# First batch's score stack loaded after two chunks, its maximum blocks spread over the chunk loop, and the second layer norm in closed form

## The chip, the cores and the metric

One Trainium2 chip, one core. The kernel runs as one program. The number that counts is the device time of an execution in microseconds (us).

## The reference

The input `x` is 4 batches of 1024 tokens of width 128. It is normalised once; attention (8 heads of width 16, low-rank projections) and a mixture of experts (8 experts, top 1, and a shared expert) both read the normalised `xn`; the expert part normalises it a second time, with weight and bias.

```python
xn = _layernorm(x)                       # (x - m) / sqrt(v + 1e-5)
# attention on xn
q, k, v = lowrank(xn, Uq, Vq, bq), lowrank(xn, Uk, Vk, bk), lowrank(xn, Uv, Vv, bv)
attn = softmax(einsum('bqhd,bkhd->bhqk', q, k) / 16 ** 0.5)
out = einsum('bhqk,bkhd->bqhd', attn, v)
# experts on xn
normed = (xn - mean(xn)) * rsqrt(var(xn) + 1e-5) * ln_w + ln_b
logits = normed @ router_w               # 8 experts
top_idx, top_score = argmax(logits), sigmoid(max(logits))
xe = normed * top_score                  # for the token's own expert
routed = silu(xe @ gate_w[e]) * (xe @ up_w[e]) @ down_w[e]
shared = silu(normed @ sh_gate) * (normed @ sh_up) @ sh_down
x = x + out + (xn + routed + shared)
```

## The kernel before

Each engine (TensorE = PE, VectorE = DVE, ScalarE = ACT, GpSimd = POOL, and the queue of SyncE = SP) has an instruction list written out by hand, in order; semaphores connect the lists. The work has four stages.

**Chunk loop.** The 4096 tokens are 8 chunks of 512. For chunk n VectorE takes the moments of x (`bn_stats`, `bn_aggr`, L568 to L573), GpSimd raises variance + eps to the power -0.5 (L376), VectorE writes xn (L577), takes the moments of xn again, GpSimd takes the second root, and VectorE writes the twice normalised z into `ZALL` (L577 with ZALL). TensorE transposes xn (L817), multiplies it by the three projections (L830 for q and k, L832 for v, into PSUM banks 2, 3 and 4 or 5), transposes z (L842) and computes the router's logits (L807). ScalarE copies xn's transpose (L469), writes q and k as fp32 (L483) and as a first bf16 part (L484). VectorE subtracts the first part (L619), ScalarE rounds the rest to the second part (L473), GpSimd subtracts to the third (L401). VectorE adds the bias to v (L622). SP writes the three bf16 parts of q and k to DRAM (L288, 768 KB a chunk, from `PARTS`, which has two buffers), and ScalarE may write a `PARTS` buffer again only when the DMA of two chunks before has landed (`parts_out`, L481).

**Stack and blocks.** The scores use six products of parts. `QS` and `KS` hold, for two batches at a time, the parts stacked over 96 partitions: a slot is 16 partitions by 8 heads by 1024 tokens, 256 KB, read back from DRAM (L274), twelve to a batch. For the softmax maximum every head of every batch is computed in blocks: one 96x128 by 96x512 matmul (L792) into bank 4 or 5, and one maximum over it on VectorE (L631). TensorE's block m waits until VectorE has done block m-2. There are 128 blocks to a batch; the first 80 (`block(None, ...)`) are done ahead of the main loop. The 64th of these ends a group of four heads; `finalize` splits its maxima and TensorE transposes them (the "nm" step, L911).

**Routing.** Logits, one-hot, ranks and row numbers (`DSTI`, L698, which is semaphore `place_done`), a chain on VectorE with two matmuls (L854, L855) in it. Then GpSimd scatters all tokens into expert order in DRAM (`slot_x`), 32 indirect DMAs (L416); `slot_x` is filled with zeros before (L264).

**Shared expert.** 8 chunks of 4 gaps (n = 4c + gap). TensorE: `gate_up` (L864) in gaps 0 and 1, `down` of the chunk before (L873) in gap 2; ScalarE: tanh (L549); VectorE: two operations a half (L711, L712) and the addition to `RES` (L718). `GAP_BLOCKS` says how many blocks stand in each gap. The first two tiles of routed tokens start in gaps `PRE_AT`: a tile is loaded by SP after all 32 scatters have landed (L308), transposed (L899), multiplied (L901) and so on. Then comes the main loop: scores (L931), exp (L527), values (L946), with the blocks of the next group and the other routed tiles between them.

## Time and profile before

| | us |
|---|---|
| median of 3 runs | 662.79 |
| lowest, highest | 662.13, 664.08 |
| the profiled execution | 666.43 |
| its span on the core | 664.7 |
| busy PE, DVE, ACT, POOL | 586.4, 495.3, 373.1, 129.1 |

The span is what the records of one execution cover; 1.7 us of that execution lie outside it. In all views a row of the timeline is: start and duration in us, engine, line, what is written from what, how many instructions, and in brackets the idle time before it with what ended that. A busy TensorE at half clock does half the work: the window rows give the granted clock as a share of 2.4 GHz.

### The profile page before, as it was taken

How to read it: one execution, taken by the hardware profiler on the slowest of the kernel's cores; microseconds unless marked ns; L12 is line 12 of the kernel's file. 1: busy time of each engine (PE TensorE's matmuls, PEld its weight loads, DVE VectorE, ACT ScalarE, POOL GpSimd, SP SyncE). 2: the span in 40 equal slices, each digit the busy share in tenths (PEclk: the TensorE clock that was granted, in tenths of full speed). 3: DMA queues.
4: the chain of work that ended last, by engine and by line, in shares of the span. 5: the costliest groups of instructions: out<-in, count | busy, mean ns of one | idle time of the engine just before them, and what ended most of it. 6: DMA issues, size and time to landing. Idle time of an engine off the chain costs nothing.

```text
span 664.7 us, 10621 instructions
## 1 busy us (share of the span) xinstructions
PE 586.4 (88%) x4002; PEld 254.6 (38%) x4002; DVE 495.3 (75%) x1009; ACT 373.1 (56%) x520; POOL 129.1 (19%) x127
## 2 busy tenths in 40 slices
PE   2736546788889999999999999999999999999996
PEld 1525332334443434443444344344433434333332
DVE  6969537799977787788878787878787878788240
ACT  1535520011226757666666666676666666766896
POOL 6657230774000000000000000000000000057630
PEclk9969666699999999999999999999999999999999
DMA  5969959921000000000165000003720000011130
GB/s 130 156 149 174 156 145 237 170 78 32 9 6 13 17 13 19 13 13 17 30 114 90 15 13 17 17 14 69 117 52 14 13 17 13 15 37 48 51 104 25
DMA packets 49221, 40.40 MB, mean 61 GB/s; under 512 B 6579, under 2 KB 41907, under 8 KB 49171
## 3 DMA queue, kind: packets, MB, share of 16 engines
q1 hardware_dynamic: 47123, 35.50, 27.8%
q0 software_dynamic: 2048, 4.23, 2.5%
q8 instruction: 32, 0.52, 0.3%
q14 instruction: 18, 0.15, 0.1%
...
## 4 chain that ended last, share of the span: by engine, by line
PE 71%; DVE 13%; DMA 5%; ACT 3%; issue 3%; POOL 2%; SPq 1%; ACTq 0%; DVEq 0%
PE PS L946 19%; PE PS L792 18%; PE PS L931 15%; DVE MXP L631 6%; PE PS L901 5%; DMA split_scr<-U 4%; PE PS L896 4%; PE PS L864 3%; PE PS L906 2%; ACT U L527 2%; PE PS L916 1%; DVE U L712 1%; DVE U L711 1%; POOL U L401 1%; DVE U L619 1%
## 5 line engine op out<-in xcount | busy, mean ns | idle before, releaser
L631 DVE TENSOR_REDUCE MXP<-PS 128x1 f32<-128x512 f32 x512 | 336.6, 688 | 94.6 <-PE PS L792 94.1
L527 ACT ACTIVATE U<-PS 128x1024 f32<-128x1024 f32 x256 | 252.2, 1022 | 88.8 <-PE PS L931 82.9
L792 PE MATMUL PS<-KS,QS 96*128 96x512 bf16 x512 | 197.0, 393 | 26.8 <-DVE MXP L631 19.9
L946 PE MATMUL PS<-U 128*32 128x256 f32 x2048 | 159.5, 390 | 0.4 <-ACT U L527 0.4
L931 PE MATMUL PS<-QS,KS 99*128 99x512 bf16 x512 | 151.1, 379 | 1.8 <-ACT U L527 0.9
L792 PEld LDWEIGHTS PS<-KS,QS 96*128 96x128 bf16 x512 | 49.7, 97 | 143.9 <-DVE MXP L631 90.2
L425 POOL COPY U<-VALL 128x544 f32 (+1 forms) x8 | 5.3, 665 | 414.4 <-PE PS L946 414.4
L946 PEld LDWEIGHTS PS<-U 128*32 128x32 f32 x2048 | 42.5, 108 | 79.0 <-issue 73.2
L931 PEld LDWEIGHTS PS<-QS,KS 99*128 99x128 bf16 x512 | 47.6, 98 | 61.1 <-issue 15.0
L549 ACT ACTIVATE U<-PS 128x512 f32<-128x512 f32 x16 | 9.6, 597 | 60.7 <-PE PS L864 60.7
L508 ACT ACTIVATE U<-PS 128x256 f32<-128x256 f32 x41 | 15.7, 383 | 48.7 <-PE PS L906 48.7
L901 PE MATMUL PS<-WGU,U 128*128 x82 | 41.9, 592 | 0.0
L830 PE MATMUL PS<-U,WQKV 128*128 128x512 f32 x32 | 22.6, 844 | 16.1 <-issue 14.4
L416 POOL DMA_INDIRECT slot_x<-ZALL,DSTI x32 | 30.9, 965 | 27.2 <-DVE DSTI L698 17.8
L864 PE MATMUL PS<-XFT,SHGU 128*128 128x512 f32 x64 | 34.2, 662 | 0.0
L442 POOL DMA_INDIRECT ZALL<-slot_y,DSTI x32 | 30.3, 947 | 17.6 <-issue 9.1
L736 DVE RECIPROCAL REC<-PS 128x16 f32<-128x16 f32 x16 | 4.0, 250 | 35.4 <-PE PS L916 35.4
L483 ACT ACTIVATE U<-PS,BQK 128x512 f32<-128x512 f32 x16 | 11.0, 687 | 33.2 <-DMA split_scr<-U 25.0
L896 PE MATMUL PS<-WD,U 128*128 x164 | 29.1, 300 | 0.0
L896 PEld LDWEIGHTS PS<-WD,U 128*128 128x128 f32 x164 | 21.4, 190 | 16.4 <-issue 16.4
L619 DVE TENSOR_TENSOR U<-U 128x1024 f32<-128x1024 f32 x8 | 10.3, 1284 | 22.2 <-ACT U L484 22.2
L817 PE MATMUL PS<-IDF,U 128*128 128x128 f32 x32 | 6.9, 355 | 19.7 <-DVE U L577 17.5
...
## 6 DMA issues: line engine op xcount, KB each, us to landing
...
U<-slot_x SPq DMA_DIRECT2D x43, 65.0 KB, 1.8
...
```

The source lines that it names most:

```text
L416: pool.indirect_dma_start(out=slot_x[:, :], out_offset=bass.IndirectOffsetOnAxis(ap=DSTI[:, t:t + 1], axis=0), in_=ZALL[:, t, :], in_offse ...
L442: pool.indirect_dma_start(out=ZALL[:, t, 0:D], out_offset=None, in_=slot_y[:, :], in_offset=bass.IndirectOffsetOnAxis(ap=DSTI[:, t:t + 1], ...
L527: nc.scalar.activation(PR[:, (v % 2) * 2 + hp], PS[:, 2 * hp:2 * hp + 2, :], ACT.Exp, scale=SCALE).then_inc(p_done, 1)
L619: nc.vector.tensor_tensor(QF[:, q % 2], QF[:, q % 2], PARTS[:, q % 2, :, 0, :], ALU.subtract).then_inc(rest_done, 1)
L631: nc.vector.tensor_reduce(MXP[:, slot, row, j % 2:j % 2 + 1], PS[:, 4 + j % 2, :], AX.X, ALU.max).then_inc(a_max, 1)
L792: mm(PS[:, 4 + kh, :], QS[0:KR, par, head, qt * P:(qt + 1) * P], KS[0:KR, par, head, kh * CH:(kh + 1) * CH], start=True, stop=True).then_i ...
L830: mm(PS[:, 2 + k, :], WQKV[:, k, :], XNT[:, z % 2, :], start=True, stop=True)
L864: last = mm(PS[:, j, :], SHGU[:, j * P:(j + 1) * P], XFT[:, c * CH:(c + 1) * CH], start=True, stop=True)
L896: mm(PS[:, 7, 0:D], HRT[:, 1 - s, i * P:(i + 1) * P], WD[:, expert, i, :], start=(i == 0), stop=(i == IC - 1))
L901: mm(PS[:, 7, :], XET[:, s, :], WGU[:, experts[tile(b, k)], :], start=True, stop=True).then_inc(misc_ps, 1)
L931: last = mm(PS[:, 2 * hp + j, :], KS[0:KM, b % 2, head, kt * P:(kt + 1) * P], QS[0:KM, b % 2, head, qh * CH:(qh + 1) * CH], start=True, st ...
L946: last = mm(PS[j * VM:(j + 1) * VM, 6, q], VST[:, g, kt, j, :], PR[:, (u % 2) * 2 + j // 2, j % 2, q], start=(kt == 0 and part == 0), stop ...
```

## The change

It does six things.

1. The second norm in closed form. With v the variance of x, the variance of xn is v/(v+eps), so z = (x - m) * (v*(1+eps) + eps*eps)^-0.5. The second moments go; one GpSimd power works on 8 numbers a partition in place of two on 4.
2. `QS` and `KS` of batch 0 are loaded in halves of four heads (128 KB, 24 of them): the first half as soon as chunks 0 and 1 are in DRAM, the second half four at a time after the parts of chunks 2, 3 and 4. Batch 0 is 1024 tokens, so chunks 0 and 1 are all of it.
3. Ten blocks in each of the chunk loop's rounds 5 to 8, five before and five after the logits; the twelve of the routing stay; the shared stage has one a gap (28 in all). 80 as before. The two tiles start at gaps 24 and 28.
4. The order inside a round: TensorE takes the projections first; ScalarE evacuates q and k first; v goes to bank 7 alone, because banks 4 and 5 are for the blocks; each chunk's split ends one round earlier.
5. The zero fill of `slot_x` is issued after the last parts, from a row of zeros in `QS`, in 640 pieces of 4472 bytes where there were 5504 of 520. The expert weights and batch 1's stack follow it.
6. The row of ones in `KS` (3 partitions by 16 * 1024) is written by ScalarE (half) and GpSimd (half) in place of a DMA; the six loads of the factors go from SP's queue to ScalarE's.

```diff
-    GAP_BLOCKS, ROUTE_BLOCKS = (2, 3, 2, 2), 12
-    PRE_AT, PRE_STAGES, PRE_NM = (19, 23), {"yx": 0, "gu": 1, "ht": 3}, {28: 0}
+    CHUNK_BLOCKS = ((0, 0), (0, 0), (0, 0), (0, 0), (0, 0), (5, 5), (5, 5), (5, 5), (5, 5))
+    HEAD_BLOCKS = sum(sum(halves) for halves in CHUNK_BLOCKS)
+    GAP_BLOCKS, ROUTE_BLOCKS = (1, 1, 1, 1), 12
+    PRE_AT, PRE_STAGES, PRE_NM = (24, 28), {"yx": 0, "gu": 1, "ht": 3}, {14: 0}
...
         @block.sync
+            def load_first(g, slots):
+
+                for slot in slots:
                     for k in range(2):
-                        load_slot(b, k, slot)
+                        dst, src = stack_rows(0, k, slot, slice(g * HG, (g + 1) * HG))
+                        sp.dma_start(dst, src).then_inc(stack0_in[g], 16)
...
             for c in range(NCH):
-                if c == 2:
-                    for s in range(2):
-                        sp.wait_ge(parts_out[s], 32)
                 sp.wait_ge(parts_done, c + 1)
                 for k in range(2):
                     sp.dma_start(split_scr[k, :, :, c * CH:(c + 1) * CH].rearrange("a p n -> p a n"),
                                  PARTS[:, c % 2, k]).then_inc(parts_out[c % 2], 16)
-
                 if c == 1:
+                    for s in range(2):
+                        sp.wait_ge(parts_out[s], 32)
+                    load_first(0, range(NSLOT))
+                if EARLY <= c < EARLY + NSLOT // 2:
+                    load_first(1, range(2 * (c - EARLY), 2 * (c - EARLY) + 2))
+                if c == 5:
                     sp.dma_start(SHGU[:, 0:I], sh_gate).then_inc(w2_in, 16)
...
-                if 2 <= c < 2 + SHARES:
-                    load_stack(0, c - 2, SHARES)
+            sp.wait_ge(zero_set, 1)
+            sp.dma_start(slot_x.rearrange("(p a) d -> p (a d)", p=P).rearrange("p (n m) -> p n m", m=FILL),
+                         ZROW.unsqueeze(1).to_broadcast([P, 5, FILL])).then_inc(zero_out, 16)
             sp.dma_start(WGU[:, :, 0:I], gate_w.rearrange("e d i -> d e i")).then_inc(w3_in, 16)
...
         @block.gpsimd
+            pool.wait_ge(consts, 3)
+            nc.gpsimd.memset(KS[KR:KM, 1, :, :], 1.0).then_inc(ones_set, 1)
+            pool.wait_ge(ones_set, 2)
             pool.wait_ge(place_done, 1)
...
         @block.scalar
+            for k, (u, v) in enumerate(((UqT, Vq), (UkT, Vk), (UvT, Vv))):
+                act.dma_start(FAC[:, k, 0, :, :], v.rearrange("(g h) r d -> (h r) g d", g=G)).then_inc(w_in, 16)
+                act.dma_start(FAC[:, k, 1, :, :], u.rearrange("(g h) r d -> (h r) g d", g=G)).then_inc(w_in, 16)
             act.wait_ge(consts, 1)
             nc.scalar.activation(REC[:, 0, 0:1], ZER[:, 0:1], ACT.Exp)
+            nc.scalar.activation(KS[KR:KM, 0, :, :].rearrange("p h t -> p (h t)"),
+                                 ONE[KR:KM, 0:1].to_broadcast([NPART, H * S]), ACT.Copy).then_inc(ones_set, 1)
...
         @block.vector
+            for n in range(NCH + 1):
+                if n + 1 < NCH:
+                    x_moments(n + 1)
+                if n < NCH:
+                    dve.wait_ge(rstd_done, n + 1)
+                    if n >= 2:
+                        dve.wait_ge(xnT_ps, n - 1)
+                        dve.wait_ge(res_done, n - 1)
+                    normalize(n, lambda j: XN[:, n % 2, j, :], 0).then_inc(xn_done, 1)
+                    normalize(n, lambda j: ZALL[:, n * TC + j, 0:D], 1).then_inc(z_done, 1)
+                if n == 0:
+                    place_projections()
+                for m in chunk_blocks(n, 0):
+                    block(None, m)
+                if n >= 1:
+                    q = n - 1
+                    dve.wait_ge(qk_ev, q + 1)
+                    nc.vector.tensor_tensor(QF[:, q % 2], QF[:, q % 2], PARTS[:, q % 2, :, 0, :], ALU.subtract).then_inc(rest_done, 1)
...
+                            PS[:, 7, j * D:(j + 1) * D].rearrange("p (h d) -> p h d", h=H),
...
+                for m in chunk_blocks(n, 1):
+                    block(None, m)
```

The instruction lists show the three places. **TensorE, one late round of the chunk loop.** L817 and in the new list L851 transpose xn, L842 and L859 z, L830/L832 and L841/L843 are the projections, L807 and L828 the logits, L792 and L811 the blocks. Before:

```order
L830 MATMUL PS<-U,WQKV 128x512 [waits v_ev,qk_ev,xnT_ev]
L830 MATMUL PS<-U,WQKV 128x512
L832 MATMUL PS<-WQKV,U 128x128 x4
L807 MATMUL PS<-RW,XFT 128x8 [waits xfT_ev]
L807 MATMUL PS<-RW,XFT 128x8 x3
L842 MATMUL PS<-IDF,ZALL 128x128 [waits xfT_ev,z_done]
L842 MATMUL PS<-IDF,ZALL 128x128 x3
L817 MATMUL PS<-IDF,U 128x128 [waits xnT_ev,xn_done]
L817 MATMUL PS<-IDF,U 128x128 x3
```

And now (round 5, from the transposes of z on, to the projections of round 6):

```order
L851 MATMUL PS<-IDF,U 128x128 x3
L859 MATMUL PS<-IDF,ZALL 128x128 [waits xfT_ev,z_done]
L859 MATMUL PS<-IDF,ZALL 128x128 x3
L811 MATMUL PS<-KS,QS 128x512 [waits stack0_in0]
L811 MATMUL PS<-KS,QS 128x512
L811 MATMUL PS<-KS,QS 128x512 [waits a_max] x3
L828 MATMUL PS<-RW,XFT 128x8 [waits xfT_ev]
L828 MATMUL PS<-RW,XFT 128x8 x3
L811 MATMUL PS<-KS,QS 128x512 [waits a_max] x5
L841 MATMUL PS<-U,WQKV 128x512 [waits v_ev,qk_ev,xnT_ev]
```

The ten blocks stand between the transposes of a round and the next chunk's projections, which now wait for `v_ev` of the chunk just before.

**SyncE's queue, around chunk 2's parts** (L288 and L296 write parts, L274 and L286 read a slot). Before:

```order
L294 DMA SHD<-in_sh_down_dram 128x2x128
L288 DMA split_scr<-U 128x3x512 [waits parts_done,parts_out1,parts_out0]
L288 DMA split_scr<-U 128x3x512
L274 DMA QS<-split_scr 16x8x1024
L274 DMA KS<-split_scr 16x8x1024
L274 DMA QS<-split_scr 16x8x1024
L274 DMA KS<-split_scr 16x8x1024
L288 DMA split_scr<-U 128x3x512 [waits parts_done]
```

And now (the first row is the last of twelve reads of the first half):

```order
L286 DMA KS<-split_scr 16x4x1024
L296 DMA split_scr<-U 128x3x512 [waits parts_done]
L296 DMA split_scr<-U 128x3x512
L286 DMA QS<-split_scr 16x4x1024
L286 DMA KS<-split_scr 16x4x1024
L286 DMA QS<-split_scr 16x4x1024
L286 DMA KS<-split_scr 16x4x1024
L296 DMA split_scr<-U 128x3x512 [waits parts_done]
```

All twelve reads of the first half now stand ahead of the parts of chunk 2; before, those parts went first.

**ScalarE's list, its first instructions.** Before:

```order
L462 ACT_TABLE_LOAD
L462 ACTIVATE REC<-ZER 128x1 [waits consts]
L469 ACTIVATE U<-PS 128x512 [waits xnT_ps] x2
L483 ACTIVATE U<-PS,BQK 128x512 [waits w_in,qkv_ps]
L484 ACTIVATE U<-PS,BQK 128x512
L483 ACTIVATE U<-PS,BQK 128x512
```

And now (L497 copies xn's transpose, L505 writes `XFT`, L492 evacuates q):

```order
L477 DMA FAC<-in_Vv_dram 128x2x16
L478 DMA FAC<-in_Uv_dram 128x2x16
L480 ACT_TABLE_LOAD
L480 ACTIVATE REC<-ZER 128x1 [waits consts]
L481 ACTIVATE KS<-ONE 3x8192
L497 ACTIVATE U<-PS 128x512 [waits xnT_ps]
L505 ACTIVATE XFT<-PS,LNC 128x512 [waits b_in,zT_ps]
L492 ACTIVATE U<-PS,BQK 128x512 [waits qkv_ps]
```

Six DMA issues (two of them shown) and the copy of 3 by 8192 ones now stand ahead of the first copy of xn's transpose.

## Rows read from the trace of the kernel before

**Rows 1.** Busy time by stretch: stretch, its length, busy us of each engine, granted clock, DMA share, GB/s
```profile
0.00:16.00 16.00, 3.34 (x21) 2.68 (x22) 10.31 (x57) 2.31 (x4) 9.98 (x22) 1.00 0.51 128
16.00:93.60 77.60, 44.77 (x209) 30.27 (x208) 54.34 (x196) 36.46 (x55) 38.83 (x26) 0.77 0.92 158
93.60:116.00 22.40, 15.88 (x34) 6.66 (x34) 16.96 (x40) 1.64 (x4) 4.28 (x5) 0.59 0.91 210
116.00:196.40 80.40, 64.91 (x273) 34.40 (x274) 69.74 (x118) 12.17 (x22) 33.28 (x35) 0.94 0.32 61
196.40:664.70 468.30, 457.46 (x3470) 180.53 (x3467) 343.95 (x601) 320.57 (x437) 42.69 (x40) 1.00 0.17 35
```

**Rows 2.** The waits, 0 to 100 us: total, times, longest
```profile
ACT U L483 <- DMA split_scr<-U: 25.0, 4, 8.5
```

**Rows 3.** The timeline of the chunk loop: start, duration, engine, line, tiles
```profile
50.23 0.87 DVE L568 BATCH_NORM_STATS2 ST<-U 128x6 f32<-128x128 f32 x4
...
51.63 1.11 DVE L577 TENSOR_SCALAR ZALL<-U,MV,RSTD 128x128 f32<-128x128 f32 x4
...
52.72 1.96 PE L830 MATMUL PS<-U,WQKV 128*128 128x512 f32 x4 [0.64 <-issue]
...
55.60 0.69 ACT L483 ACTIVATE U<-PS,BQK 128x512 f32<-128x512 f32 x1 [0.63 <-PE PS L832]
...
57.33 0.70 ACT L484 ACTIVATE U<-PS,BQK 128x512 bf16<-128x512 f32 x1
...
60.68 1.22 DVE L619 TENSOR_TENSOR U<-U 128x1024 f32<-128x1024 f32 x1
...
61.81 0.88 DVE L622 TENSOR_TENSOR VALL<-PS,BVR 128x128 f32<-128x128 f32 x4
...
62.60 3.18 DVE L577 TENSOR_SCALAR U<-RES,MV,RSTD 128x128 f32<-128x128 f32 x4
...
69.82 3.75 PE L830 MATMUL PS<-U,WQKV 128*128 128x512 f32 x4 [2.87 <-issue]
```

**Rows 4.** The windows: 57 to 61.5 us, columns as in Rows 1
```profile
57.00:61.50 4.50, 3.23 (x18) 2.27 (x19) 4.40 (x19) 2.29 (x4) 2.89 (x4) 1.00 1.08 118
```

**Rows 5.** The chain of waits: start, duration, what 
```profile
36.85 5.22 DMA split_scr<-U
...
57.62 9.58 DMA split_scr<-U
```

**Rows 6.** The timeline of the start
```profile
0.80 1.28 ACT L462 ACT_TABLE_LOAD   x1 [0.80 <-PEq L1003]
...
4.45 0.47 SPq L251 DMA_DIRECT2D FAC<-in_Uv_dram  x1
...
15.53 3.62 PE L830 MATMUL PS<-U,WQKV 128*128 128x512 f32 x4
```

**Rows 7.** Groups of instructions by line, 130 to 225 us
```profile
L422 POOL MEMSET U<- 128x2048 f32 x1 | 1.8, 1830 | 0.0
...
L512 ACT ACTIVATE U<-PS 12x1024 bf16<-12x1024 bf16 x1 | 1.0, 1012 | 0.4 <-PE PS L911 0.4
```

**Rows 8.** The timeline of the routing: six blocks, and the first scatter
```profile
104.50 4.08 DVE L631 TENSOR_REDUCE MXP<-PS 128x1 f32<-128x512 f32 x6 [2.59 <-PE PS L792]
...
115.31 1.21 POOL L416 DMA_INDIRECT slot_x<-ZALL,DSTI  x1 [17.75 <-DVE DSTI L698]
```

**Rows 9.** The timeline of SyncE: the first row loads after the scatter
```profile
157.05 0.82 SPq L308 DMA_DIRECT2D U<-slot_x  x2
```

**Rows 10.** DMA issues of the page: size, us to landing
```profile
U<-slot_x SPq DMA_DIRECT2D x43, 65.0 KB, 1.8
```

**Rows 11.** The timeline of TensorE: end of the shared stage, first scores
```profile
181.01 1.95 PE L873 MATMUL PS<-SHD,U 128*128 128x128 f32 x16
...
185.56 1.88 PE L864 MATMUL PS<-XFT,SHGU 128*128 128x512 f32 x4
...
196.39 1.03 PE L931 MATMUL PS<-QS,KS 99*128 99x512 bf16 x4
```

256 lines of the change are left out of this document (120 added, 136 removed).

## The prediction

> **What bounds the kernel now.** I read the busy time by stretch first [rows 1]. The reader is to see that the main loop, from 196.4 us on, has TensorE busy 457 of 468 us at full clock. The change leaves its instructions as they are, so I take those 468 us over unchanged. All that can move lies ahead of it. There the chunk loop (to 93.6) has no full engine: VectorE 54 of 78, TensorE 45 and that partly at half clock. The DMA engines are busy 0.92 of the time. The routing (to 116) is a chain. The shared stage (to 196.4) has VectorE busy 70 of 80 us: it is VectorE's stage, and 68 of its operations are block maxima. The second view, the waits, says what stops the chunk loop: ScalarE waits 25.0 us in four pieces for the parts to land in DRAM before it may write `PARTS` again [rows 2]. Third, the timeline gives the durations [rows 3], the chain the landings [rows 5].
>
> **The path after the change.** Of 40 maxima moved out of the shared stage each costs 0.68 us (six in 4.08) [rows 8], 27 us on VectorE. The question is what of it comes back in the chunk loop, and what limits the shared stage once VectorE doesn't. I follow the program in time.
>
> Start. ScalarE has six DMA issues of 0.47, the table load of 1.28 from 0.8 on [rows 6], then the 8192 ones: 1024 elements on 12 partitions take 1.01 [rows 7], so eight times that, 8.1 as an estimate. Then the copy of xn's transpose. TensorE's first projections start at about 13.9 instead of 15.5 [rows 6]: 1.6 gained. If the ones cost nothing it would be nearer 11; if GpSimd's power on 8 numbers takes twice its time it is hidden behind the ones.
>
> Rounds 1 to 4. A round's cycle is now closed, since v has one bank: projections 2.9 at full clock (52.72 to 55.60), four evacuations to 58.0, 2.4, subtraction 1.22, v 0.88 [rows 3], together 7.5. VectorE's own round loses the second moments, 1.4 us (50.23 to 51.63) [rows 3], but GpSimd's addition to `RES` now starts when z is done, just ahead of the subtraction, and two-input operations of both have held each other up (a normalisation of 1.1 took 3.18 beside GpSimd) [rows 3]. Bounds 7.5 and 9; I take 8.3, half a microsecond of overlap lost, nearer to the undisturbed row. Chunk 0's v is done at 23.3 (13.9, slow projections 4.9, then 4.5), chunk 3's at 48.2.
>
> The waits of rows 2. With the zero fill gone the first of them goes. What is late next is chunk 2's parts, because twelve reads of the first half stand ahead of them in SyncE's queue. Chunk 1's parts are issued at 34.0 and land 5 us later [rows 5], 39. Twelve reads of 131 KB are 1.57 MB; while the queue works off stack reads it moves 118 GB/s [rows 4]: 13.3 us, and about a microsecond until the last lands, 53.5. There TensorE can start the first block. The parts of chunk 2 follow at 57.5, and only then may ScalarE evacuate chunk 4 (free to do so at 51). So a wait of some 6 us stays, with five blocks under it. Round 5 ends at 65.4 (2.4, 2.1, five blocks 3.4). From here each round brings 768 KB of parts and 512 KB of reads, less than 8 us of DMA, under rounds of 12 us and more: no further wait.
>
> Rounds 6 to 8. VectorE in series: moments 1.7, norms 2.2, transposes of z 0.8, five blocks 3.4, subtraction and v 2.1, five blocks 3.4, 13.6; round 7 has no moments, 11.9; round 8 has neither but waits for its projections, 11.8. The clock is the open point: after an idle TensorE the same projections begin with four in 3.75 where they take 1.96 [rows 3], and blocks alone leave it idle two thirds of the time. The granted clock was 0.59 of 2.4 GHz in the routing, blocks between small steps [rows 1]. I add 3.5 us for two slow starts in three; 0 and 7 are the bounds. The loop ends at 106.2.
>
> Routing. Before, from the first of the last six blocks (104.50) to the scatter (115.31) it took 10.8, with v done at 93.5 [rows 8, 1]; after the loop there are six blocks 4.1, one-hot 2.3, ranks 2.6, six blocks 4.1, ranks to rows 6.7: 19.8. The scatter starts at 126.0, 10.7 later than before. Two things could hold it up. The fill is issued at about 105, 0.77 MB and 2.86 MB behind it; at the 210 GB/s of that stretch [rows 1] it lands at 122 to 123, at the 118 of rows 4 at 136. I take the first, because its pieces are long and go to DRAM: hidden by the routing. GpSimd's ones take 4 times 1.83 [rows 7], 7.3 us, hidden before 126 as well, if they don't hold VectorE up; bounds 0 and 3 us.
>
> On that last point the Trainium skill, SBUF — State Buffer, "Who interferes with whom", says that a VectorE operation with two SBUF inputs contends only with a GpSimd operation that reads SBUF. By this rule the ones, a pure write, would cost the one-hot steps nothing. No row here shows a GpSimd write beside such steps; by the normalisation row the sum would be up to 3 us more.
>
> Shared stage. VectorE's chunk falls from 9 blocks to 4. TensorE's chunk is two gates (1.88, overlapping a little: 3.4), `down` 1.95 [rows 11], four blocks 0.9: 6.3 with little idle, so it would pass gap 24 some 40 us after its start, at about 167. But tile 0 needs all 32 scatters: 41.7 us from the first of them to SyncE's load (115.31 to 157.05) [rows 8, 9], paced by GpSimd's issues, and 1.8 to land [rows 10]. 126.0 + 41.7 + 1.8 = 169.5. TensorE waits there 2 to 3 us. Before, this chain was hidden behind VectorE; now it sets the end. After it stand three gate halves 5.3, three `down` 5.9, the rest of two tiles about 3 and waits of 2.5: 17 (bounds 14.5 and 19). The first scores come at 186.5 instead of 196.4 [rows 11].
>
> **The sum.** 186.5 - 196.4 = -9.9 us. Against the profiled span of 664.7 that is 654.8, against the profiled execution (666.43) 656.5. The median of the runs is 3.6 below that execution; the forecast for it is 662.8 - 9.9 = 652.9.
>
> **The rivals.**
>
> The chunk loop takes the blocks almost free. Full clock throughout (-3.5) and cycles of 7.5 (-2): the scatter starts at 120.5, the end comes at 181.0: 647.4. For it: the chunk loop had 23 us of idle VectorE and the waits of rows 2. Against it: the clock of 0.77 there [rows 1].
>
> The gain is eaten by the first stack half. If half-size reads run at half the rate, the 13.3 us become 26.6, chunk 4 is held until 71, and every microsecond goes through scatter and tile 0 to the end: -9.9 + 10 (3.3 of it under the VectorE work already waiting) = 662.9, no change. For it: landing times of 9.6 behind other traffic [rows 5]; against it: the pieces are 2 KB as before.
>
> Slower: rounds 6 to 8 run in series. TensorE's list puts the ten blocks of a round between transposes and the next projections, and the projections wait for v of the chunk just before. If no part overlaps and the clock is half, a round is projections 5.1, evacuation 2.4, subtraction and v 2.1, ten blocks 6.8, transposes 1.6: 18.0, three of them 54 instead of 40.8. The scatter starts at 139.2, the end is 3.3 after that of before: 666.1. It decides from 16.9 us a round on. Against it: in its list VectorE has moments and norms to do while TensorE projects, and five blocks while ScalarE evacuates.
>
> **How the numbers follow.** A measurement of this kernel can tell about 0.3%, 2 us, from no change. Chances: forecast (647.5 to 658) 0.60, the fast rival 0.20, no change with its surroundings 0.11, slower 0.09. Part of the first lies near its edge, none beyond 660.8. Faster 0.80, same 0.11, slower 0.09. The unknown costs are the clock (0 to 7), the cycle (-2 to +2), the tail (-2.5 to +2), the ones (0 to 3), the fill (0 to 10, unlikely): the range is 644.5 to 661.0; it leaves out most of the two last cases.
>
> **What would show it.** The first projections at 13 to 15 us; the first block at about 53.5, its wait ended by the stack; one long wait of the q evacuation for the parts, 5 to 7 us; rounds of 12 to 15 us; first scatter at 120 to 130, scores 60 us after it; a wait of TensorE for tile 0's rows. The prediction is wrong if the scatter starts later than 135, if it waits for the fill, or if the shared stage goes on to be limited by VectorE. If tile 0 is not waited for, the scatter chain is not the bound and the end comes from TensorE's own list.

## The result, and the profile after

The changed kernel takes 658.10 us (median of 8 runs, 656.1 to 661.0), the kernel before 663.13 us (8 runs, 662.13 to 664.08). The ratio is 0.9927, 95% interval 0.9903 to 0.9951: faster by 0.73%, 5.0 us, where 9.9 was forecast. The sign and the range (644.5 to 661.0) hold, the size is half of what was forecast. The profiled execution took 660.2 us, its span is 658.5 (before: 666.43 and 664.7). It is one of the slower ones of this kernel, 2.1 us above the median, which matters where two traces are compared below.

The busy time by stretch of the kernel after, columns as in [rows 1]. The stretches are chosen anew: the chunk loop's first and second part, the routing, the shared stage. In this section line numbers are those of the kernel after (L841/L843 projections, L811 and L619 a block and its maximum, L668 v, L431 the scatter, L884/L893 gate and `down` of the shared stage, L919 tile 0's transpose, L951 scores).

```profile
16.00:52.00 36.00, 23.94 (x111) 17.60 (x110) 22.89 (x80) 18.03 (x28) 17.58 (x12) 0.74 0.53 93
52.00:110.00 58.00, 44.97 (x150) 22.97 (x149) 44.98 (x107) 17.86 (x27) 21.59 (x14) 0.71 0.47 117
110.00:128.00 18.00, 10.89 (x21) 4.16 (x21) 14.25 (x35) 1.42 (x3) 4.80 (x2) 0.67 1.08 331
128.00:190.00 62.00, 52.64 (x225) 31.00 (x226) 45.80 (x79) 12.12 (x22) 33.96 (x35) 0.89 0.54 89
```

Before, the shared stage had VectorE busy 70 of 80 us [rows 1]. Now it is 46 of 62: VectorE no longer sets this stage, as forecast. But the granted clock (the figure before the DMA share) is 0.67 to 0.74 up to 128 us and 0.89 behind it.

TensorE's timeline in the chunk loop: start, duration, and in brackets the idle time before the first of the group and what ended it.

```profile
13.20 3.47 PE L841 MATMUL PS<-U,WQKV 128*128 128x512 f32 x4
22.33 3.06 PE L841 MATMUL PS<-U,WQKV 128*128 128x512 f32 x4 [3.11 <-DVE VALL L668]
31.51 3.75 PE L841 MATMUL PS<-U,WQKV 128*128 128x512 f32 x4 [2.99 <-DVE VALL L668]
41.56 3.75 PE L841 MATMUL PS<-U,WQKV 128*128 128x512 f32 x4 [2.99 <-DVE VALL L668]
51.67 3.75 PE L841 MATMUL PS<-U,WQKV 128*128 128x512 f32 x4 [2.97 <-DVE VALL L668]
65.81 3.62 PE L841 MATMUL PS<-U,WQKV 128*128 128x512 f32 x4
79.63 3.62 PE L841 MATMUL PS<-U,WQKV 128*128 128x512 f32 x4
93.38 3.62 PE L841 MATMUL PS<-U,WQKV 128*128 128x512 f32 x4
```

From the third round on every round projects at half clock (1.2 of 2.4 GHz), 3.6 to 3.75 us for what takes 1.96 at full clock [rows 3]; the first two, 3.47 and 3.06, catch a part of it. In rounds 2 to 5 the projections stand behind a 3.0 us wait for VectorE to take v out of bank 7. The rounds take 9.2, 10.05 and 10.1 us, where 8.3 was forecast, and then 14.1, 13.8 and 13.75.

The waits of 15 to 110 us (total, times, longest), all of ScalarE's and the one of TensorE's for v:

```profile
ACT U L492 <- PE PS L843: 41.4, 8, 6.8
ACT U L500 <- DVE U L663: 12.6, 8, 2.5
...
PE PS L841 <- DVE VALL L668: 12.1, 4, 3.1
```

The 25.0 us for parts [rows 2] are gone altogether; ScalarE waits for TensorE instead. The wait of some 6 us that was forecast in this place isn't there.

Routing and the end of the shared stage, from the timeline of all engines, columns as above (`slot_x<-QS` is the zero fill):

```profile
107.22 0.67 SPq L309 DMA_DIRECT2D slot_x<-QS  x1
...
107.85 6.92 POOL L424 MEMSET KS<- 3x8192 bf16 x1
...
112.15 0.42 DVE L685 TENSOR_TENSOR OH<-LG,MXL 128x256 f32<-128x256 f32 x1
...
127.97 1.21 POOL L431 DMA_INDIRECT slot_x<-ZALL,DSTI  x1 [13.20 <-DVE DSTI L717]
...
169.67 1.12 SPq L324 DMA_DIRECT2D U<-slot_x  x2
...
171.81 0.45 PE L919 MATMUL PS<-IDF,U 128*128 128x128 f32 x1 [5.15 <-DMA U<-slot_x]
172.05 3.62 PE L884 MATMUL PS<-XFT,SHGU 128*128 128x512 f32 x4
...
190.88 1.03 PE L951 MATMUL PS<-QS,KS 99*128 99x512 bf16 x4
```

The first scatter waits for its slot numbers and for nothing else. It comes 12.7 us later than before [rows 8]. From there to the load of tile 0's rows it is 41.7 us, to the microsecond's tenth as before [rows 8, 9]. TensorE comes to this place at 166.7, where 167 was forecast, waits 5.15 us for the rows and goes on at half clock: the gates at 172.05 take 3.62, those before and after 1.88. The scores start 5.5 us earlier than before [rows 11]; from there to the end it is 467.6 us where it was 468.3.

The chain of waits between 120 and 200 us, summed by line:

```profile
by line: POOL slot_x L431 37.4%; issue 14.1%; PE PS L884 8.6%; PE PS L893 4.8%; PE PS L811 3.1%; DMA slot_x<-ZALL,DSTI 2.8%; PE PS L966 2.8%; PE PS L951 2.7%; DMA U<-slot_x 2.5%; DVE MXP L619 2.5%; ACT U L545 2.4%; PE PS L921 1.5%; PE PS L9
```

The largest share is the scatters' (L431): their chain is the bound of this stage now, as the forecast had it. One row of the page's DMA issues bears on the moved fill (its last figure is us from issue to landing):

```profile
slot_x<-QS SPq DMA_DIRECT2D x1, 2795.0 KB, 12.0
```

### The profile page after: what moved, and what is told of

Read it like the earlier page. It is cut to its first block, busy times and chain, and to the rows that moved or that the text cites. A ratio compares the mean times of both kernels' runs of the same rounds, so it can differ in the third digit from the quotient of the medians.

```text
span 658.5 us, 10567 instructions
## 1 busy us (share of the span) xinstructions
PE 596.2 (91%) x4002; PEld 260.5 (40%) x4002; DVE 483.6 (73%) x946; ACT 379.8 (58%) x521; POOL 131.1 (20%) x119
## 4 chain that ended last, share of the span: by engine, by line
PE 75%; DVE 10%; POOL 5%; issue 5%; ACT 4%; DMA 1%; ACTq 0%; POOLq 0%; DVEq 0%
PE PS L966 20%; PE PS L811 17%; PE PS L951 15%; PE PS L921 5%; DVE MXP L619 5%; POOL slot_x L431 5%; PE PS L841 4%; PE PS L916 4%; PE PS L926 2%; ACT U L545 2%; PE PS L843 2%; PE PS L936 1%; PE PS L884 1%; DVE VALL L668 1%; ACT U L492 1%
## 5 line engine op out<-in xcount | busy, mean ns | idle before, releaser
L619 DVE TENSOR_REDUCE MXP<-PS 128x1 f32<-128x512 f32 x512 | 337.8, 688 | 109.6 <-PE PS L811 108.2
L811 PE MATMUL PS<-KS,QS 96*128 96x512 bf16 x512 | 200.7, 397 | 22.6 <-DVE MXP L619 22.6
L951 PE MATMUL PS<-QS,KS 99*128 99x512 bf16 x512 | 151.1, 379 | 1.5 <-ACT U L545 0.9
L811 PEld LDWEIGHTS PS<-KS,QS 96*128 96x128 bf16 x512 | 50.0, 98 | 136.0 <-DVE MXP L619 95.0
L951 PEld LDWEIGHTS PS<-QS,KS 99*128 99x128 bf16 x512 | 47.6, 98 | 60.7 <-issue 15.6
L841 PE MATMUL PS<-U,WQKV 128*128 128x512 f32 x32 | 28.6, 1050 | 12.1 <-DVE VALL L668 12.1
L431 POOL DMA_INDIRECT slot_x<-ZALL,DSTI x32 | 30.9, 966 | 22.7 <-DVE DSTI L717 13.2
L884 PE MATMUL PS<-XFT,SHGU 128*128 128x512 f32 x64 | 35.0, 675 | 0.0
L492 ACT ACTIVATE U<-PS,BQK 128x512 f32<-128x512 f32 x16 | 11.0, 687 | 41.4 <-PE PS L843 41.4
L916 PEld LDWEIGHTS PS<-WD,U 128*128 128x128 f32 x164 | 21.5, 190 | 16.9 <-issue 16.9
L413 POOL TENSOR_TENSOR U<-U 128x1024 bf16<-128x1024 f32 x8 | 17.0, 2122 | 46.8 <-ACT U L500 46.8
L521 ACT ACTIVATE U<-PS,LNC 128x128 f32<-128x128 f32 x42 | 19.0, 452 | 5.2 <-PE PS L919 5.2
## 6 DMA issues: line engine op xcount, KB each, us to landing
QS<-split_scr SPq DMA_DIRECT2D x12, 128.0 KB, 6.9
```

The costliest lines, as they stand in the source:

```text
L431: pool.indirect_dma_start(out=slot_x[:, :], out_offset=bass.IndirectOffsetOnAxis(ap=DSTI[:, t:t + 1], axis=0), in_=ZALL[:, t, :], in_offse ...
L521: nc.scalar.activation(XET[:, s, :], PS[:, 7, D:D + P], ACT.Identity, bias=LNC[:, 1:2], scale=LNC[:, 0:1]).then_inc(misc_read, 1)
L619: nc.vector.tensor_reduce(MXP[:, slot, row, j % 2:j % 2 + 1], PS[:, 4 + j % 2, :], AX.X, ALU.max).then_inc(a_max, 1)
L811: mm(PS[:, 4 + kh, :], QS[0:KR, par, head, qt * P:(qt + 1) * P], KS[0:KR, par, head, kh * CH:(kh + 1) * CH], start=True, stop=True).then_i ...
L841: mm(PS[:, 2 + k, :], WQKV[:, k, :], XNT[:, z, :], start=True, stop=True)
L884: last = mm(PS[:, j, :], SHGU[:, j * P:(j + 1) * P], XFT[:, c * CH:(c + 1) * CH], start=True, stop=True)
```

## The experiments

Theory: the change's gain is cut by TensorE's clock. A wait of about 3 us in each early round, and one of 5 us at tile 0, leave it at half clock afterwards. Rivals: the 40 blocks moved into the chunk loop cost there what they save later; another term (fill, closed-form norm, the route's blocks, the tiles' places) carries or eats the gain. The first four kernels below ran on one chip, the next four on a second, the three after them on a third and the last on a fourth, each time with the kernel before in between; "ratio" is against that. Ratios of runs on different chips are therefore set side by side with some caution. Added lines shift the line numbers of a run; where they matter they are named.

### The blocks back where they were

```diff
-    CHUNK_BLOCKS = ((0, 0), ... (5, 5), (5, 5), (5, 5), (5, 5))
-    GAP_BLOCKS, ROUTE_BLOCKS = (1, 1, 1, 1), 12
-    PRE_AT, ... = (24, 28), ..., {14: 0}
+    CHUNK_BLOCKS = ((0, 0),) * 9
+    GAP_BLOCKS, ROUTE_BLOCKS = (2, 3, 2, 2), 12
+    PRE_AT, ... = (19, 23), ..., {28: 0}
```

> The changed kernel with the block distribution of before: no blocks in the chunk loop, twelve in the routing, 68 in the shared stage, tiles at gaps 19 and 23. All else of the change stays. Theory (the 40 moved blocks cost the chunk loop about as much as they free in the shared stage, because every microsecond ahead of the scatter goes through its 41.7 us to tile 0): the chunk loop ends about 20 us earlier than in the changed kernel (87 instead of 107), the first scatter starts near 108, the shared stage is VectorE's again, 80 us, first scores at 188 to 191, total within 3 us of the changed kernel (655 to 661). Rival (moving the blocks is what brings the gain): first scores at 196 or later, total 663 or more, that is no gain over the kernel before.

660.59 us (658.25 to 662.51), ratio 0.9931 (0.9906 to 0.9955); the change itself has 0.9927 (0.9903 to 0.9951). The first scatter comes at 110.82, 17.2 us earlier than after the change, and from there to the scores it is 80.3 us, 17.4 longer. The theory held in the main, the rival missed. Within the noise the 40 blocks are a pure exchange; of the 17.2 us, 2.0 stand there already at the fifth round (49.66 instead of 51.67), up to which the two kernels have the same instructions. Against the kernel before, the scatter alone is 4.5 us earlier and the shared stage 0.8 shorter: together 5.3 of the change's gain of 5.5 to the scores, and they come without the moved blocks, from the rest of the change. The early rounds show the same wait and the same half clock without any block (timeline):

```profile
39.54 3.75 PE L841 MATMUL PS<-U,WQKV 128*128 128x512 f32 x4 [2.99 <-DVE VALL L668]
```

### v in two banks

Banks 4 and 5 are free until the first block; v of chunks 0 to 3 goes there by turns, the later ones to bank 7.

```diff
+        def two_banks(n):
+            return n <= 4
+        def v_bank(n):
+            return 4 + n % 2 if two_banks(n) else 7
...
-                        pe.wait_ge(v_ev, n - 1)
+                        if not two_banks(n):
+                            pe.wait_ge(v_ev, n - 1)
+                        elif n >= 3:
+                            pe.wait_ge(v_ev, n - 2)
...
```

> The changed kernel with v of chunks 0 to 3 written alternately to banks 5 and 4, so that TensorE's projections of rounds 2 to 4 wait for the v of two chunks before and not of the last one; from round 5 on one bank as in the change. Theory (rounds 2 to 4 take 10.1 us in the changed kernel because TensorE idles 3.0 us for v and then starts at half clock): rounds of 8 us, chunk 3's v done 6 us earlier (45.5), then a wait for chunk 2's parts of 2 to 4 us takes part of it back; first scatter 3 to 4 us earlier, total 3 to 4 us less than the changed kernel (about 654.5). Rival (VectorE and GpSimd set the round): rounds stay at 9 to 10 us and the total stays at 658.

653.38 us (651.13 to 653.71), ratio 0.9817 (0.9798 to 0.9835). TensorE's rounds, the wait of ScalarE that the prediction had expected in the changed kernel, and the first scatter, from the timeline (L852 projections, L500 the evacuation of q, L439 the scatter):

```profile
35.90 1.99 PE L852 MATMUL PS<-U,WQKV 128*128 128x512 f32 x4 [1.33 <-ACT U L505]
44.59 3.76 PE L852 MATMUL PS<-U,WQKV 128*128 128x512 f32 x4
58.90 3.62 PE L852 MATMUL PS<-U,WQKV 128*128 128x512 f32 x4
...
51.98 0.69 ACT L500 ACTIVATE U<-PS,BQK 128x512 f32<-128x512 f32 x1 [7.04 <-DMA split_scr<-U]
...
119.76 1.21 POOL L439 DMA_INDIRECT slot_x<-ZALL,DSTI  x1 [13.20 <-DVE DSTI L725]
```

The wait for v is gone, the rounds after the first take 7.5 and 8.7 us by turns, and with rounds as short as forecast the forecast's wait for parts appears. It costs less than its 7.04 us: TensorE's projections of this chunk end only at 49.50, so that 2.5 us of it are left behind them. Round 6 still starts 6.9 us earlier than after the change, and the scatter 8.2, where the theory had 3 to 4.

### The same waits, kept warm

The changed kernel with one bank, and work that nobody reads in TensorE's idle time:

```diff
+                if 1 <= n <= 4:
+                    for _ in range(12):
+                        mm(PS[:, 5, 0:D], IDF[:, :], ONE[:, :], start=True, stop=True)
```

> The changed kernel with twelve extra fp32 128x128 by 128x128 matmuls (2.6 us at full clock) into bank 5 behind the logits of rounds 1 to 4; nobody reads them. They fill the time in which TensorE waits for v. Theory (the half clock after the idle 3.0 us is the cost, not the closed cycle itself): projections of 2.9 instead of 5.3 us in rounds 2 to 4, rounds of 7.7 to 8.3, the same 3 to 4 us less as with two banks (about 654.5). Rival (the closed cycle costs, the clock doesn't): rounds stay at 10 us or get longer by the extra work, total 658 or more.

654.01 us (652.58 to 655.1), ratio 0.9838 (0.9822 to 0.9853). This is the run that parts the two readings of the 3.0 us wait. The dependence on bank 7 is still there, only the engine isn't idle in it (timeline; L867 is the added work):

```profile
35.78 2.62 PE L867 MATMUL PS<-ONE,IDF 128*128 128x128 f32 x22
38.24 1.88 PE L841 MATMUL PS<-U,WQKV 128*128 128x512 f32 x4
```

The projections fall from 3.75 to 1.88, the rounds from 10.1 to 8.1 (30.31, 38.24, 46.36), and the scatter comes at 120.65 instead of 127.97. So the bank by itself costs next to nothing; what it costs is the clock. Of the scatter's 7.3 us, 4.7 are there when round 6 starts (61.14 instead of 65.81); the rest comes in rounds 6 and 7, whose projections here take 2.76 and 3.15 instead of 3.62. This trace is the fastest execution of its kernel and the changed kernel's a slow one: by the ratios the filled waits are worth some 5.9 us. Here too ScalarE then waits 7.72 us for the parts, 5.1 of them behind the end of the projections (49.13).

### The tiles two gaps later

```diff
-    PRE_AT, PRE_STAGES, PRE_NM = (24, 28), {"yx": 0, "gu": 1, "ht": 3}, {14: 0}
+    PRE_AT, PRE_STAGES, PRE_NM = (26, 29), {"yx": 0, "gu": 1, "ht": 2}, {14: 0}
```

> The changed kernel with the first two tiles at gaps 26 and 29 instead of 24 and 28 and the hidden transposes one gap sooner. Theory (TensorE waits 5.2 us at gap 24 for tile 0's rows, and begins again at half clock): gate half, down and three blocks, about 4 us of TensorE, go ahead of that wait; the wait falls to 1 or 2 us, first scores 3 to 4 us earlier, total about 654.5. Rival (the wait is only moved, and the tile's own steps behind it are closer together and cost what was won): no change, 658.

658.76 us (655.88 to 659.88), ratio 0.9902 (0.988 to 0.9924). TensorE's wait for tile 0's rows falls from 5.15 to 1.92 us, but from the first scatter to the scores it is 64.1 us where it was 62.9: the two gaps' work that is now ahead of the tile is missing behind it. Nothing is gained in this stage. That the time is level all the same comes from a scatter at 123.82, and this in turn from the rounds ahead of it: the projections of rounds 2 to 7 took 3.63, 2.75, 3.75, 3.75, 2.75 and 3.14 where the changed kernel's took 3.06, then 3.75 three times, then 3.62 twice, with the same instructions. So which round catches the full clock differs from run to run.

### The late fill alone

The kernel before, with only the zero fill (in its 520-byte pieces) behind the last parts. The line is moved, not changed.

```diff
-            sp.dma_start(slot_x.rearrange("(p a) d -> p a d", p=P), ZER...).then_inc(zero_out, 16)
             for c in range(NCH):
...
+            sp.dma_start(slot_x.rearrange("(p a) d -> p a d", p=P), ZER...).then_inc(zero_out, 16)
             sp.dma_start(WGU[:, :, 0:I], gate_w...
```

> The kernel before with one thing of the change: SyncE's zero fill of slot_x is queued behind the last of the first batch's parts instead of ahead of them (the loads of parts keep their 520-byte pieces, the blocks and the norms stay). Theory: the fill takes queue time from the loads on which ScalarE's copies of parts wait for up to 25.0 us in all before; some of these waits get shorter, and as the loads of 520-byte pieces remain slow, half of them at most: 655 to 661, ratio 0.985 to 0.997. The fill ends long before the scatters. Rival: the waits are the loads' own rate (small pieces), the fill is a small part of the traffic in the chunk loop, and the time stays at 661 to 664. A slower result (over 665) would mean that the fill now delays the scatters.

664.11 us (661.32 to 664.95), ratio 1.0024 (1.0011 to 1.0037). Both the theory and the rival missed: it is slower, if not by the 665 us named, and for the reason named there. (The 520-byte pieces are the fill's; the expectation ascribes them to the loads of parts.) The waits for parts do fall, from 25.0 to 15.8 us, but the fill is now what the first scatter waits for, as the timeline shows:

```profile
92.42 0.67 SPq L294 DMA_DIRECT2D slot_x<-ZER  x1
...
116.93 1.21 POOL L415 DMA_INDIRECT slot_x<-ZALL,DSTI  x1 [23.93 <-DMA slot_x<-ZER]
```

And from the page's DMA issues of the same run (the last figure is us to landing):

```profile
slot_x<-ZER SPq DMA_DIRECT2D x1, 2795.0 KB, 23.6
```

2795 KB take 23.6 us to land in 520-byte pieces and 12.0 in pieces of 4472 bytes. The same holds in every trace, whatever else is under way: 20.6 to 23.6 in the three kernels with short pieces, 11.6 to 13.3 in the eleven with long ones. (The row of zeros that is read is another one too; that was not separated.) Issued at 107.2 and with 23.6 to land, the fill would have held up the scatter of the changed kernel by some 3 us: the prediction's "hidden" rests on the long pieces.

### The closed-form norm alone

The kernel before, with z written right behind xn from one set of statistics (`RSTD` has both roots), and without the second moments.

```diff
-                    dve.wait_ge(xn_done, n + 1)
-                    moments(xn_tile(n), 2 + n % 2)
...
-                    dve.wait_ge(rstd_done, min(2 * z + 3, 2 * NCH))
-                    normalize(xn_tile(z), ...).then_inc(z_done, 1)
+                    for j in range(TC):
+                        last = nc.vector.tensor_scalar(ZALL[:, n * TC + j, 0:D], x_tile(n)(j), MV[:, n % 2, j, 0:1],
+                                                       RSTD[:, 2 + n % 2, j:j + 1], ALU.subtract, ALU.mult)
...
```

> The kernel before with one thing of the change: the second norm in closed form, so that z is written in the same round right behind xn from the first norm's numbers, and GpSimd has two powers in a row where it had one in each of two places. Theory: VectorE has less to do and z comes earlier, but the chunk loop's rounds are set by the loads of the parts and by TensorE, so that the gain is small: 659 to 663, ratio 0.994 to 1.0. Rival: the second norm stood in the chain of each round (statistics of xn, a power, z), so that its removal shortens each round by 1 to 2 us: 650 to 656.

661.93 us (660.82 to 662.73), ratio 0.9998 (0.9987 to 1.0009). VectorE is busy 12.3 us less over the kernel (483.0 instead of 495.3), and nothing comes of it; ScalarE still waits 25.5 us for the parts. The rival falls.

### The route's blocks moved behind the scatter

```diff
-    GAP_BLOCKS, ROUTE_BLOCKS = (1, 1, 1, 1), 12
-    ... {14: 0}
+    GAP_BLOCKS, ROUTE_BLOCKS = (1, 1, 2, 1), 0
+    ... {20: 0}
```

> The changed kernel, with the 12 maximum blocks that stand between the chunk loop and the one-hot work moved into the shared stage, so that the scatters have no blocks ahead of them. Theory: the chain one-hot, slot numbers, scatters sets the end of the first batch's part, and the blocks ahead of it are some 6 x 1.2 us of VectorE work in it; the first scatter comes at 119 to 122 instead of 127.97, and the shared stage, in which VectorE was busy 47.65 of 66 us, takes the blocks into its idle time: 650 to 655, ratio 0.979 to 0.987. Rival: VectorE becomes the bound of the shared stage (as in the run with the blocks of before, where the scatters started at 110.82 and nothing was gained): 657 to 661, ratio 0.989 to 0.996.

656.40 us (654.68 to 657.46), ratio 0.9918 (0.9902 to 0.9934), which can't be told from the change's 0.9927. The theory's 650 to 655 missed, the rival's ratio holds. The scatter comes 9.7 us earlier, at 118.26, but 3.7 of that is there before the edit has any effect: the last round starts at 89.66 instead of 93.38. The edit itself brings 6.0 us ahead of the scatter, and the way from the scatter to the scores grows from 62.9 to 67.2 us, by 4.3; tile 0 is not waited for any more. The first scatter in the timeline:

```profile
118.26 1.21 POOL L431 DMA_INDIRECT slot_x<-ZALL,DSTI  x1 [7.25 <-DVE DSTI L717]
```

And the busy time from there to the scores (columns as in [rows 1]); VectorE is busy 54 of 67 us, where it was 46 of 62:

```profile
118.00:185.00 67.00, 56.18 (x242) 32.55 (x243) 53.65 (x91) 12.06 (x22) 33.98 (x35) 0.91 0.58 109
```

The 3.7 us come from early rounds that ran better with the same instructions. Two of them projected at full clock right behind the wait of 3.0 us, and ScalarE then waited for the parts (timeline):

```profile
31.32 1.96 PE L841 MATMUL PS<-U,WQKV 128*128 128x512 f32 x4 [2.99 <-DVE VALL L668]
...
48.43 1.96 PE L841 MATMUL PS<-U,WQKV 128*128 128x512 f32 x4 [2.99 <-DVE VALL L668]
...
55.35 0.69 ACT L492 ACTIVATE U<-PS,BQK 128x512 f32<-128x512 f32 x1 [6.10 <-DMA split_scr<-U]
```

The wait for v is thus mostly, and not always, followed by half clock.

**Both edits together.** This run has v of chunks 0 to 3 in two banks, and the twelve blocks of the routing moved to the shared stage.

> The changed kernel with both edits: v of chunks 0 to 3 in two banks (653.38 by itself) and the 12 blocks of the route moved to the shared stage. Theory: the two gains are in different stages and add: first scatter at 111 to 114, total 646 to 650, ratio 0.971 to 0.978. Rival: the shared stage is bound by VectorE, and an earlier scatter only brings more blocks into it: 652 to 656.

652.22 us (651.02 to 653.02), ratio 0.9848 (0.9835 to 0.9861). With two banks alone it was 0.9817, on another chip. The scatter comes at 116.00 instead of 119.76, the scores at 183.23 instead of 182.53. Counted from the start of the last round, so that the early rounds drop out, the edit gives 5.8 us ahead of the scatter and takes 4.5 behind it. The rival holds in the main: of the 6 us that the blocks free in the routing, more than 4 are paid for in the shared stage, and what is left is not seen in the time.

### Two banks, and work in the idle time of the late rounds

```diff
+                if n >= 5:
+                    for _ in range(12):
+                        mm(PS[:, 6, 3 * P:4 * P], IDF[:, :], ONE[:, :], start=True, stop=True)
```

> The kernel with v in two banks, with 12 more multiplications of 128 columns (into columns of bank 6 that nobody reads) behind the logits of each round from the fifth on, where TensorE idles 2.1 us for VectorE's subtraction and v before it goes on with the round's second five blocks. Question: are the rounds with blocks, 13.8 us where 11.9 was predicted, that long because their projections run at half clock (3.62 where 1.96)? Theory: yes, the clock stays up, the projections take 2 us, rounds 6 to 8 fall to some 12 us, the scatter comes 4 to 6 us earlier than 119.8, and the time falls by 3 to 5 us more, to a ratio of 0.974 to 0.979 (against 0.9817 without). Rival: VectorE sets these rounds, which is idle only while TensorE projects anyway; the projections get shorter and the rounds by less than 0.7: ratio 0.980 to 0.984.

656.41 us (653.39 to 657.48), ratio 0.9900 (0.9875 to 0.9925): slower than two banks alone, and outside both expected ranges. Twelve of them were too many. They took 2.92 us at full clock and 5.47 where the clock was down, in an idle of 2.1 (timeline; L878 is the added work):

```profile
69.51 5.47 PE L878 MATMUL PS<-ONE,IDF 128*128 128x128 f32 x24
...
77.61 1.88 PE L852 MATMUL PS<-U,WQKV 128*128 128x512 f32 x4
...
84.52 2.92 PE L878 MATMUL PS<-ONE,IDF 128*128 128x128 f32 x24
...
89.87 1.88 PE L852 MATMUL PS<-U,WQKV 128*128 128x512 f32 x4
```

That round takes 17.0 us, but the next, at full clock and with the surplus work in it, 12.3 instead of 13.4. The question was not settled by this run, only sharpened.

### Work in the wait for tile 0

```diff
+                    if b is None and k == 0:
+                        for _ in range(9):
+                            mm(PS[:, 7, :], IDF[:, :], XFT[:, 0:CH], start=True, stop=True)
                     pe.wait_ge(xs_in[s], (tile(b, k) // 2 + 1) * 16)
```

> The changed kernel, with nine more multiplications of 128 x 512 (about 0.47 us each at full clock, into bank 7, which the next real write overwrites) just ahead of the wait for tile 0's rows, in which TensorE idles 5.15 us and after which it goes on at half clock (the next gate takes 3.62 instead of 1.88). Theory: the tail from the tile's rows to the first scores, 19.1 us where 17 was predicted, has 1.7 to 2 us of half clock in it: it falls to about 17.3, the time by about 2 us, ratio 0.988 to 0.991. Rival: the tail is set by VectorE's blocks and the tile's steps, and the slow gate is hidden: tail 18.5 to 19.5, ratio 0.9905 to 0.995. A loss would mean that the extra work ends behind the rows.

658.00 us (656.73 to 658.84), ratio 0.9933 (0.9916 to 0.995). My size for one of these was wrong by two: in this type a multiplication of 128 x 512 is two passes of 0.44 us, so nine take 7.9 us and end 2 us behind the rows (timeline; L920 is the added work, L922 tile 0's transpose, L954 the scores).

```profile
163.95 7.89 PE L920 MATMUL PS<-XFT,IDF 128*128 128x512 f32 x18
171.67 0.27 PE L922 MATMUL PS<-IDF,U 128*128 128x128 f32 x1
171.78 1.88 PE L884 MATMUL PS<-XFT,SHGU 128*128 128x512 f32 x4
...
188.32 1.03 PE L954 MATMUL PS<-QS,KS 99*128 99x512 bf16 x4
```

No gain in time, but the trace answers what was asked: the tail, from tile 0's transpose to the scores, takes 16.7 us at full clock and 19.1 in the changed kernel. In the four other kernels with the tile in this place and an unfilled wait of 5 to 6 us it is 18.2 to 19.1. The prediction's tail was 17.

### Chunk 2's parts ahead of half of the reads

Two banks, and:

```diff
                 if c == 1:
-                    load_first(0, range(NSLOT))
+                    load_first(0, range(NSLOT // 2))
+                if c == 2:
+                    load_first(0, range(NSLOT // 2, NSLOT))
```

> The kernel with v in two banks, in which the parts of chunk 2 stand behind six of the twelve reads of the first stack half in SyncE's queue, and no longer behind all twelve. Theory: ScalarE's wait of 7.04 us for the parts, which is what the prediction had in this place, is due to the queue; it vanishes or falls below 1 us, the first block comes at about the same time (50), the fifth round begins earlier, and 2 to 5 us of it reach the scatter: ratio 0.974 to 0.979 (against 0.9817). Rival: the wait is hidden under the five blocks of the round, which need the stack anyway, or VectorE's blocks pass the gain by: ratio 0.980 to 0.984.

653.24 us (653.12 to 653.76), ratio 0.9861 (0.9844 to 0.9878). ScalarE's wait for parts is gone, as the theory had it, and nothing is won, as the rival had it: TensorE's first block now waits 1.0 us for the stack, and round 6 starts at 60.83 (58.90 without the edit). 1.2 of these 1.9 us are there at the fifth round, ahead of the edit's place; the fifth round itself takes 15.0 us where it took 14.3.

### Both fills cut to size

Two banks, with five of the small multiplications in each round from the fifth on, and five of the large ones ahead of tile 0's rows (the edits to the changed kernel, without those of the two banks):

```diff
+                if n >= 5:
+                    for _ in range(5):
+                        mm(PS[:, 6, 3 * P:4 * P], IDF[:, :], ONE[:, :], start=True, stop=True)
...
+                    if b is None and k == 0:
+                        for _ in range(5):
+                            mm(PS[:, 7, :], IDF[:, :], XFT[:, 0:CH], start=True, stop=True)
```

> The kernel with v in two banks (0.9817 of the time before, on another chip) with both fills cut to the length of the idle time: five multiplications of 128 columns in each round from the fifth on (0.24 us each at full clock, 1.2 in an idle of 2.1), and five of 128 x 512 ahead of the wait for tile 0's rows (0.88 us each as the last run showed, 4.4 in an idle of 5.2). Theory: the tail from tile 0's rows to the first scores falls from 19.1 to 16.7 and none of it is lost to the fill: scores 60 to 61 us after the first scatter instead of 62.8; the projections of rounds 6 to 8 take 1.9 to 2.8 instead of 3.6 and the rounds 12 to 12.8; ratio 0.972 to 0.979. Rival: only the tail comes (the clock of the rounds falls in other gaps): ratio 0.977 to 0.981. Second rival: the ends meet elsewhere and nothing comes: 0.981 to 0.985.

645.14 us (644.19 to 647.45), ratio 0.9751 (0.9724 to 0.9778): 16.2 us less than the kernel before, and the best of all. The clock in the two places in question, from the timeline (L878 and L934 are the added work, L936 tile 0's transpose, L898 the gates, L968 the scores):

```profile
61.25 3.62 PE L852 MATMUL PS<-U,WQKV 128*128 128x512 f32 x4
70.10 1.36 PE L878 MATMUL PS<-ONE,IDF 128*128 128x128 f32 x10
74.20 1.88 PE L852 MATMUL PS<-U,WQKV 128*128 128x512 f32 x4
...
85.22 1.88 PE L852 MATMUL PS<-U,WQKV 128*128 128x512 f32 x4
...
117.06 1.21 POOL L439 DMA_INDIRECT slot_x<-ZALL,DSTI  x1 [12.80 <-DVE DSTI L725]
...
154.83 4.46 PE L934 MATMUL PS<-XFT,IDF 128*128 128x512 f32 x10
160.62 0.33 PE L936 MATMUL PS<-IDF,U 128*128 128x128 f32 x1 [1.34 <-DMA U<-slot_x]
160.78 1.88 PE L898 MATMUL PS<-XFT,SHGU 128*128 128x512 f32 x4
...
177.33 1.03 PE L968 MATMUL PS<-QS,KS 99*128 99x512 bf16 x4
```

Rounds 6 and 7 take 12.95 and 11.0 us (13.8 each after the change, 13.1 and 13.4 with two banks alone), the tail 16.7 (19.1), scatter to scores 60.3 (62.9). The theory holds in both places.

## Why the prediction was right and wrong, step by step

**The balance.** Forecast and trace of the changed kernel, in us:

| step | forecast | traced | difference |
|---|---|---|---|
| first projections | 13.9 | 13.2 | -0.7 |
| v of chunk 3 done | 48.2 | 51.5 | +3.3 |
| ScalarE's wait for chunk 2's parts | about 6 | none | |
| round 6 starts | 65.4 | 65.8 | +0.4 |
| loop ends | 106.2 | 107.1 | +0.9 |
| first scatter | 126.0 | 128.0 | +2.0 |
| tile 0's rows in | 169.5 | 171.8 | +2.3 |
| first scores | 186.5 | 190.9 | +4.4 |

To the scores the forecast was -9.9, and it is -9.9 + 4.4 = -5.5. The 4.4 us are 2.1 in the tail, 1.1 in the routing, 0.5 in rounds 6 to 8, 0.3 between scatter and rows, and only 0.4 up to round 6, because there two errors cancel (below). The main loop took 0.7 less. The profiled execution stands 2.1 above the median of its kernel after the change, 3.3 before it, which takes 1.2 from the gain: -5.5 - 0.7 + 1.2 = -5.0, the measured difference.

**The failed step** is the clock of TensorE in two terms of the sum: the cycle of rounds 1 to 4, 8.3 us, and the tail, 17 us. Both were priced at full clock, although each has a wait of TensorE ahead of it. The prediction had the clock as one open point of rounds 6 to 8, with 3.5 us and 0 and 7 as bounds. Half clock costs at three places:

1. Rounds 1 to 4. The forecast's cycle of 8.3 (bounds 7.5 to 9) has projections of 2.9 in it "at full clock". It named the closed cycle and overlooked that the cycle leaves TensorE idle for 3.0 us before each projection. The rounds took 9.2 to 10.1; kept warm in the same wait, they take 8.1. So the cycle was right for an engine at full clock, and its clock was wrong. Chunk 3's v is 3.3 us late although the first projections were 0.7 early. Filling the waits is worth 4.7 us at the start of round 6 between the two traces, some 5.9 us of the time by the ratios.
2. The tail. 17 was forecast, 19.1 came; at full clock it is 16.7 in two runs, which is also what the prediction's four terms add up to. The prediction had 2 to 3 us of wait for the rows, 5.15 came, and it had no price for what such a wait does to the next gates. It is 2.1 of the 4.4 us missed.
3. Rounds 6 to 8. Here the half clock was counted, and the sum (40.8 for three rounds) is close to the traced 41.3. With the clock up a round falls from 13.8 to 11.0; the forecast's 11.9 for round 7 was a fair size for that.

The two rest terms are small: routing 20.9 where 19.8 stood, and 0.3 between scatter and rows. No run takes the routing's 1.1 us apart.

The range's lower end, 644.5, is 0.4 lower than its bounds add up to (652.9 - 8.0); nothing hangs on it.

**Two errors that cancelled.** That round 6 starts at 65.8 as forecast is no confirmation. The early rounds were 3.3 us slower than forecast. The way from chunk 3's v to round 6, forecast at 17.2 us with the wait for parts in it, took 14.3, because the slow rounds hid that wait. Nor was the wait as long as forecast where it does appear. The forecast had 6.5 us of it behind the end of the projections (51 to 57.5); the traces have 5.1 kept warm, 4.1 with the route's blocks moved (51.27 to 55.35) and 2.5 with two banks. The run with the route's blocks moved is the plain test: it has the instructions of the change, reached the fifth round at 48.43 as forecast, and started round 6 at 62.27, 3.1 us earlier than forecast. So the wait was right in kind and its term too long. The mechanism behind it, twelve reads at 118 GB/s ahead of the parts in the queue, holds: from 44 to 51 us the changed kernel moves just that:

```profile
44.00:51.00 7.00, 4.71 (x26) 3.85 (x24) 3.54 (x12) 3.14 (x6) 3.11 (x2) 0.74 1.09 118
```

But the first block there waits for TensorE (57.93), not for the stack, which was forecast for 53.5. And the run with the other queue order shows that the wait, once there, is not on the path: without it nothing is gained.

**The moved blocks.** The prediction asked what of the 27 us "comes back in the chunk loop". The answer is nearly all that it frees: 17.2 us at the scatter against 17.4 in the shared stage. The two tile places and the twelve routing blocks are exchanges of the same kind. The forecast's path was right, but it credited the gain to the blocks; by the run with the blocks put back it lies ahead of the scatter in what the other parts of the change do. Of these the late fill alone loses 0.24% and the closed form alone has no measurable effect. The rest (the halved stack reads, the order inside a round, the earlier first projections) was not run part by part, so which of them, or which joint effect, gives the 4.5 us stays open. 2.3 us of lead are there at the first projections (13.20 instead of 15.53).

**Right.** The fill is hidden: it lands 12.0 us after 107.2, so at 119.2, and the scatter waits for the slot numbers. The ones are hidden on both engines: 7.03 us on ScalarE (8.1 estimated) and 6.92 on GpSimd (7.3). On ScalarE this is so only because something else is as late: the copy behind the ones ends at 13.14, but VectorE has the projections' weights in place no earlier than 13.02, so the forecast's "nearer 11" for ones that cost nothing would not have come. The scatter chain sets the shared stage: 41.7 us of issues. GpSimd's power on 8 numbers takes 1.84 us where 4 took about 1.04, not on the path of the rounds.

On the bounds for the ones: while GpSimd writes from 107.85 to 114.77, VectorE's two-input steps with SBUF inputs at 112.15 and behind take 0.42 us, the same as before without a write beside them. The rule of the Trainium skill, SBUF — State Buffer, "Who interferes with whom", is that a two-input VectorE instruction contends with a GpSimd instruction that reads SBUF and not with one that only writes it. This row agrees, and the other bound, up to 3 us, falls. The row from which that bound was taken, the normalisation of 3.18 us [rows 3], is a `TENSOR_SCALAR` with one tensor as input, so it was no example of two-input steps in the first place.

The clock stands in the Trainium skill too: TensorE: Matmul & The Clock Gate, "Loop structure matters more than you think", sketches a good loop in which VectorE's copy out of PSUM between two groups of multiplications doesn't cost warmth, and in which the next group follows at once. In one bank it can't follow at once: it waits 2.99 us for v's copy, and then takes 3.75 where it is 1.88 with the wait filled. The rows agree with the sketch's condition, if not in every round (in two of 22 it took 1.96 all the same); the forecast's cycle of 8.3 had taken the first half of it for granted.

**The rivals.** The fast one (full clock, 647.4) was a statement on the clock, and its condition was not met by the change. The best version, with the clock mostly up, measures 645.1, with scatter and scores at 117.06 and 177.33 where this rival had 120.5 and 181.0. But it has a second bank too, so its closeness doesn't confirm the size; with one bank and only the early waits filled it is 654.0. No change by a slow stack half: refuted by 118 GB/s, and, kept warm, by a first block that starts at 51.08 as the stack lands, 15.3 us after the first of its twelve reads, where this rival had 26.6. Rounds in series at 18.0: they took 13.8 although at half clock, not near the 16.9 from which this rival would decide.
